# Four heads per weighted sum, 128-wide projections and three expert weight sets in a one-core image transformer

**Profiler page.** The page is one execution under the profiler, slowest core; times in us unless marked ns, Lnnn a source line. Parts: engine busy times, 40 slices in busy tenths (PEclk is TensorE's granted clock), DMA queues, the critical chain, the costliest instruction groups (busy, mean ns, idle before and its releaser), DMA issues.

```text
span 1015.4 us, 18451 instructions
## 1 busy us (share of the span) xinstructions
PE 812.7 (80%) x5952; PEld 691.5 (68%) x5953; DVE 389.6 (38%) x818; ACT 277.0 (27%) x400; POOL 393.8 (39%) x569
## 2 busy tenths in 40 slices
PE   1237678889999898988740979999999999999960
PEld 1135355666666666665430979999999999999960
DVE  3010246666666566665439811111111111111118
ACT  0012145445555555554310001111111111111110
POOL 6710124444454545444330523444334343344410
PEclk9998599999999999999855579999999999999985
DMA  7500332333343333333020227143266656465129
GB/s 209 74 5 16 71 72 71 71 72 80 74 85 83 78 82 82 70 71 72 1 124 0 75 78 207 51 140 94 92 165 191 179 151 172 121 181 167 43 66 330
DMA packets 84201, 103.25 MB, mean 102 GB/s; under 512 B 14686, under 2 KB 69838, under 8 KB 83980
## 3 DMA queue, kind: packets, MB, share of 16 engines
q1 hardware_dynamic: 75020, 84.98, 32.4%
q0 software_dynamic: 9152, 17.90, 6.5%
HBM read 139.96 MB, written 25.36 MB: 163 GB/s over the span
## 4 chain that ended last, share of the span: by engine, by line
PE 38%; DVE 6%; SPq 2%; DMA 2%; issue 1%; POOL 1%; ACT 0%; DVEq 0%; POOLq 0%
PE BK L412 14%; PE BK L401 10%; PE BK L402 10%; PE BK L380 2%; DVE hr L581 2%; PE BK L390 2%; DMA shared<-pair_rows 1%; DMA shared<-eb 1%; SPq L319 0%; DVE pixels L533 0%; SPq L325 0%; DMA shared<-x_rows,shared 0%; DVE shared L492 0%; DVE shared L525 0%; DMA pair_rows<-shared 0%
## 5 line engine op out<-in xcount | busy, mean ns | idle before, releaser
L401 PE MATMUL BK<-shared 96*128 96x128 f32 x948 | 184.9, 276 | 0.9 <-DMA shared<-eb 0.8
L402 PE MATMUL BK<-shared 97*128 97x128 f32 x948 | 184.6, 276 | 0.0
L439 ACT ACTIVATE shared<-BK 128x768 f32<-128x768 f32 x79 | 64.0, 810 | 383.9 <-PE BK L402 343.9
L412 PE MATMUL BK<-shared 128*128 128x192 f32 x948 | 167.9, 325 | 0.0
L610 POOL DMA_INDIRECT pair_rows<-shared x79 | 78.0, 987 | 216.0 <-DVE shared L563 211.7
L412 PEld LDWEIGHTS BK<-shared 128*128 128x128 f32 x948 | 152.9, 189 | 0.4 <-DMA shared<-ew 0.2
L401 PEld LDWEIGHTS BK<-shared 96*128 96x128 f32 x948 | 148.6, 192 | 1.6 <-issue 1.5
L402 PEld LDWEIGHTS BK<-shared 97*128 97x128 f32 x948 | 144.9, 193 | 0.0
L1188 DVE TENSOR_REDUCE negmax<-BK 128x6 f32<-128x1536 f32 x64 | 112.2, 1753 | 23.2 <-PE BK L828 22.0
L555 DVE COPY shared<-BK 96x256 f32<-96x256 f32 x79 | 33.3, 421 | 217.7 <-PE BK L390 184.0
L1055 ACT ACTIVATE shared<-BK 128x1536 f32<-128x1536 f32 x64 | 92.6, 1446 | 22.2 <-PE BK L849 21.6
(11 more groups left out here) (165 smaller groups left out, 1022.1 us busy)
## 6 DMA issues: line engine op xcount, KB each, us to landing
shared<-ew SPq DMA_DIRECT2D x158, 576.0 KB
shared<-qk_parts SPq DMA_DIRECT2D x112, 96.0 KB, 3.3
qk_parts<-shared SPq DMA_DIRECT2D x32, 288.0 KB, 2.8
shared<-eb SPq DMA_DIRECT2D x79, 96.0 KB
shared<-qk_parts SPq DMA_DIRECT2D x16, 288.0 KB, 3.8
shared<-qk_parts SPq DMA_DIRECT2D x16, 192.0 KB, 4.2
x_rows<-xrow SPq DMA_DIRECT2D x1, 3072.0 KB, 8.7
xrow<-pair_rows SPq DMA_DIRECT2D x8, 384.0 KB, 7.9
```

The costliest lines, as they stand in the source:

```text
L401: nc.tensor.matmul(o, w1b[p][0:KH, 0, c * P:(c + 1) * P], xtT[p][0:KH, 0, :], start=True, stop=False)
L402: last = nc.tensor.matmul(o, w1b[p][:, 1, c * P:(c + 1) * P], xtT[p][:, 1, :], start=False, stop=True)
L412: last = nc.tensor.matmul(Y[p], hT[p][:, c * P:(c + 1) * P], w2b[p][:, c, :], start=(c == 0), stop=(c == FC - 1))
L439: nc.scalar.activation(hT[p][:, :], H[p], ACT.Gelu).then_inc(s["m_gelu"], 1)
```

**Starting point.**

- median of 3 runs: 1016.4 us (1015.21 to 1021.7)
- profiled execution: time, span: 1017.24 us, 1015.4 us
- TensorE matmul busy: 812.7 us (80%)
- TensorE weight load busy: 691.5 us (68%)
- VectorE busy: 389.6 us (38%)
- ScalarE busy: 277.0 us (27%)
- GpSimd busy: 393.8 us (39%)
- down projection (L412), chain that ended last: 14% of the span
- up projection (L401 and L402), same chain: 10% and 10%

**Computes.**

```python
q, k, v = map(split_heads, jnp.split(jnp.einsum('bte,ef->btf', x, w_qkv), 3, axis=-1))
attn = softmax(jnp.einsum('bhtd,bhsd->bhts', q, k) / sqrt(16))
out = jnp.einsum('bhts,bhsd->bhtd', attn, v)          # then w_out, b_out, layer norm, h = h + y
...
gating = top-2 of softmax(x @ Wr) as a one-hot sum    # x = layernorm(h)
h = gelu(x @ W1e + b1e, approximate=False)            # W1e: 192 x 768
y = y + gating_e * (h @ W2e + b2e)                    # W2e: 768 x 192
return x + y
```

**Change tried.** In the image steps, a group of the weighted sum now has four heads (three groups per image, 128 columns), q and k are projected as three blocks of 128 columns (two in the first stage, one in the second) instead of two times two blocks of 96, the scale goes into the weights, and the second half of the step is put in another order. In the experts there are three weight sets, and the loops over tiles are unrolled. The up projection splits its 192 rows into 128 and 64: the first 128 rows have six matmuls; the last 64 rows lie twice on the partitions, weights of three 128-column blocks on the lower and of the other three on the upper 64, and their matmuls alternate between the halves, in two PSUM banks. The bias b1 leaves the matmul and is added in the Gelu, which is now six activations a tile; a small matmul at the start of the stage lays b1 out by tile. Rows are stored in DRAM with 256 columns, the last 64 repeated, and the last 64 rows of W1 are rearranged in DRAM before the image steps.

```diff
-        w1b = [late([KH + 1, 2, FF]) for p in range(2)]
-        w2b = [late([P, FC, E]) for p in range(2)]
-        b2b = [late([P, E]) for p in range(2)]
+        w1a = [late([P, FF]) for w in range(NW)]
+        w1c = [late([P, FF // 2]) for w in range(NW)]
+        w2b = [late([P, FC, E]) for w in range(NW)]
+        b2b = [late([P, E]) for w in range(NW)]
...
-        xt = [late([P, E]) for b in range(NB)]
+        xt = [late([P, 2 * P]) for b in range(NB)]
...
-        xtT = [late([KH + 1, 2, P]) for p in range(2)]
-        hT = [late([P, FF]) for p in range(2)]
+        xtT = [late([P, 2, P]) for p in range(2)]
+        after_onehot = carve(pixels, n_pixels)
...
-        H = [BK[:, 2 * p:2 * p + 2, :].rearrange("p b n -> p (b n)")[:, 0:FF] for p in range(2)]
+        H = [[BK[:, 2 * p + c // HC, c % HC * P:(c % HC + 1) * P] for c in range(FC)] for p in range(2)]
...
+            sp.wait_ge(s["st_w1c"], 32)
+
+            def chosen(t):
+                e = sp.value_load(tab[0:1, t:t + 1], min_val=0, max_val=NE - 1)
+                new = None if t < NW else sp.value_load(r_new[0:1, t:t + 1], min_val=0, max_val=1)
+                return e, new
+
+            def first(t, e, new):
+                w = t % NW
+                wait_prev(sp, s["m_s1"], t - NW + 1)
+                sp.dma_start(w1a[w][:, :], ew1[ds(e, 1), 0:P, :].rearrange("a k f -> (a k) f"), cond=new) \
+                    .then_inc(s[f"m_wa{w}"], 16)
+                sp.dma_start(w1c[w][:, :], w1c_d[ds(e, 1), :, :].rearrange("a k f -> (a k) f"), cond=new) \
+                    .then_inc(s[f"m_wa{w}"], 16)
+
...
+            def second(t, e, new):
+                w = t % NW
+                wait_prev(sp, s["m_s2"], t - NW + 1)
+                sp.dma_start(w2b[w][:, :, :], ew2[ds(e, 1), :, :].rearrange("a (c p) d -> p (a c) d", p=P),
...
                              cond=new) \
-                    .then_inc(s[f"m_wa{p}"], 16)
-                sp.dma_start(w1b[p][KH:KH + 1, 1, :], eb1[ds(e, 1), :], cond=new).then_inc(s[f"m_wa{p}"], 16)
-
...
+                    .then_inc(s[f"m_wb{w}"], 16)
+                wait_prev(sp, s["m_y"], t - NW + 1)
+                sp.dma_start(b2b[w][:, :], eb2[ds(e, 1), :].rearrange("a d -> (a d)").partition_broadcast(P),
                              cond=new) \
-                    .then_inc(s[f"m_wb{p}"], 16)
-                wait_prev(sp, s["m_y"], t - 1)
-                sp.dma_start(b2b[p][:, :], eb2[ds(e, 1), :].rearrange("a d -> (a d)").partition_broadcast(P),
-                             cond=new) \
-                    .then_inc(s[f"m_b{p}"], 16)
...
+                    .then_inc(s[f"m_b{w}"], 16)
+
+            before = chosen(0)
+            first(0, *before)
+            for t in range(1, NTILE):
+                now = chosen(t)
+                first(t, *now)
+                second(t - 1, *before)
+                before = now
+            second(NTILE - 1, *before)
...
                                             start=(c == 0 and g == 0), stop=(c == PAIRS // CG - 1 and g == CG - 1))
                 last.then_inc(s["oh_pe"], 1)
+            pe.wait_ge(s["ld_b1"], 16)
+            pe.wait_ge(s["r_hot"], 1)
+            for c in range(FC):
+                last = nc.tensor.matmul(BK[:, 1, c * NTILE:(c + 1) * NTILE], b1r[:, c * P:(c + 1) * P], b1e[:, :],
+                                        start=True, stop=True)
+            last.then_inc(s["pe_b1"], 1)
             pe.wait_ge(s["r_meta"], 1)
...
-            def up(q, r):
-                t, p = 4 * q + r, r % 2
+            def up(t):
+                p, w = t % 2, t % NW
                 pe.wait_ge(s["m_xT"], t + 1)
-                pe.wait_ge(s[f"m_wa{p}"], 64 * q + 32 * (r // 2) + 32)
+                pe.wait_ge(s[f"m_wa{w}"], 32 * (t // NW) + 32)
                 wait_prev(pe, s["m_gelu"], t - 1)
                 for c in range(FC):
-                    o = H[p][:, c * P:(c + 1) * P]
-                    nc.tensor.matmul(o, w1b[p][0:KH, 0, c * P:(c + 1) * P], xtT[p][0:KH, 0, :], start=True, stop=False)
-                    last = nc.tensor.matmul(o, w1b[p][:, 1, c * P:(c + 1) * P], xtT[p][:, 1, :],
-                                            start=False, stop=True)
+                    nc.tensor.matmul(H[p][c], w1a[w][:, c * P:(c + 1) * P], xtT[p][:, 0, :],
+                                     start=(c % HC == 0), stop=False, skip_group_check=True)
+                for c in range(HC):
+                    for h in range(2):
+                        k = slice(h * KR, (h + 1) * KR)
+                        last = nc.tensor.matmul(H[p][h * HC + c], w1c[w][k, c * P:(c + 1) * P], xtT[p][k, 1, :],
+                                                start=False, stop=True, skip_group_check=True)
                 last.then_inc(s["m_s1"], 1)
 
-            def down(q, r):
-                t, p = 4 * q + r, r % 2
+            def down(t):
+                p, w = t % 2, t % NW
                 pe.wait_ge(s["m_gelu"], t + 1)
-                pe.wait_ge(s[f"m_wb{p}"], 32 * q + 16 * (r // 2) + 16)
+                pe.wait_ge(s[f"m_wb{w}"], 16 * (t // NW) + 16)
                 wait_prev(pe, s["m_y"], t - 1)
                 for c in range(FC):
-                    last = nc.tensor.matmul(Y[p], hT[p][:, c * P:(c + 1) * P], w2b[p][:, c, :],
+                    last = nc.tensor.matmul(Y[p], hT[p][:, c * P:(c + 1) * P], w2b[w][:, c, :],
                                             start=(c == 0), stop=(c == FC - 1))
                 last.then_inc(s["m_s2"], 1)
...
-            with pe.Fori(0, (NTILE - 3) // 4) as k:
-                for j in range(4):
-                    up(*tile_at(k, j + 2))
-                    rows_T(*tile_at(k, j + 3))
-                    down(*tile_at(k, j + 1))
-            up(*tile_at(0, NTILE - 1))
-            down(*tile_at(0, NTILE - 2))
-            down(*tile_at(0, NTILE - 1))
+            rows_T(0)
+            rows_T(1)
+            up(0)
+            for t in range(1, NTILE):
+                up(t)
+                if t + 1 < NTILE:
+                    rows_T(t + 1)
+                down(t - 1)
...
+            act.wait_ge(s["dve_b1"], 1)
+            for t in range(NTILE):
+                p = t % 2
                 act.wait_ge(s["m_s1"], t + 1)
                 wait_prev(act, s["m_s2"], t - 1)
-                nc.scalar.activation(hT[p][:, :], H[p], ACT.Gelu).then_inc(s["m_gelu"], 1)
-
-            for t in range(3):
-                gelu(0, t)
-            with act.Fori(0, (NTILE - 3) // 4) as k:
-                for j in range(4):
-                    gelu(*tile_at(k, j + 3))
+                for c in range(FC):
+                    last = nc.scalar.activation(hT[p][:, c * P:(c + 1) * P], H[p][c], ACT.Gelu, bias=b1t[:, c, t:t + 1])
+                last.then_inc(s["m_gelu"], 1)
 
```

The image steps:

```diff
             def f_qk(n, which, free, done):
 
                 pe.wait_ge(free, n + 1)
-                for h in range(2):
-                    at = which * E + h * KH
-                    for c in range(2):
-                        last = nc.tensor.matmul(M0[0:KH, h * T:(h + 1) * T], wqkv[:, c, at:at + KH], x1T[:, c, :],
-                                                start=(c == 0), stop=(c == 1))
+                for c in range(QC)[STAGE[which]]:
+                    for k in range(2):
+                        last = nc.tensor.matmul(M0[:, c % 2 * T:(c % 2 + 1) * T], wqkv[:, k, c * P:(c + 1) * P],
+                                                x1T[:, k, :], start=(k == 0), stop=(k == 1))
                 last.then_inc(done, 1)
...
 
-            def a_pv(i, p, u):
-                if u == 0:
+            def a_pv(i, p, g):
+                if g == 0:
                     pe.wait_ge(s["act_v"], i + 1)
-                pe.wait_ge(s["act_exp"], U * i + u + 1)
+                pe.wait_ge(s["act_exp"], U * i + -(-GU * (g + 1) // HU))
                 for t in range(TT):
-                    for a in range(HU):
-                        last = nc.tensor.matmul(M1[32 * a:32 * a + 32, 0:T], v[p][:, t, HU * u + a, :],
-                                                pT[u % 2][:, a, t * T:(t + 1) * T],
+                    for a in range(GU):
+                        last = nc.tensor.matmul(M1[32 * a:32 * a + 32, 0:T], v[p][:, t, GU * g + a, :],
+                                                pT[:, GU * g + a, t * T:(t + 1) * T],
                                                 start=(t == 0), stop=(t == TT - 1))
                 last.then_inc(s["pe_pv"], 1)
 
...
-                    a_pv(j, 1 - p, 3)
+                    pe.wait_ge(s["act_oT"], G * j + 2)
+                    a_pv(j, 1 - p, 2)
                 if tb:
+                    wait_prev(pe, s["dve_lg"], j2)
                     f_x1T(n)
                 if clo:
...
-                    a_st(i, p, 1)
                 if ta:
                     if tb:
                         apart(pe)
                         pe.wait_ge(s["act_v"], n + 1)
                     f_xT(n2)
```

(127 more changed lines are left out.)

103 lines of the change are left out of this document (29 added, 74 removed).

**Predicted.** TensorE was taken to fill both the expert stretch and the image steps. From 1016 us, minus 53 for expert tiles, plus 10 for late weights, minus 30 for image steps, gives 943 us, range 905 to 988 us.

**Outcome.** Run time went up by 11.1%.

The changed kernel takes 1129.98 us (median of 10 runs, 1124.5 to 1136.64), against 1016.5 us before: a ratio of 1.111, 95% interval 1.108 to 1.114. The profiled execution has a span of 1129.7 us, 114.3 us more than the 1015.4 us of before.

The account below looks back on a forecast made before the run.

Parts of the forecast that it names:

- all new waits together: Image steps: new waits for exponentials, maxima and q and k round trip cut counted 46 us gain to 30.
- Image steps, the gain: Image steps: one weighted sum, one copy wait and half the key projection go, 2.9 us a step; 30 us counted.
- Expert tiles: Expert up projection: pairs of 64-row matmuls run together, saving 0.67 us a tile, 53 us over 79 tiles.
- Late weights: Expert stage: three weight sets load an expert up to three times; 10 us allowed for late weights where experts change.
- The way it could end slower: Expert stage: pairs run one after the other and some 45 weight loads land 2 us late each, 1076 us; slower 0.07.
- The 985 us: Whole kernel: the time forecast if the 64-row expert pairs do not run together, about 985 us.

**Why the prediction was wrong.**

The forecast was 943 us, 905 to 988 us, with 0.88 for faster. The time is 1130 us.

**The main cause.** The forecast counted the matmuls of the image steps and set 16 us aside for all new waits together, the maxima and the round trip of q and k through DRAM among them. That the change also lays the q and k parts out anew in DRAM, and that the loads of q depend on it, stood in no term: it was put at nothing. That was the step that failed. In the new layout the parts of q no longer follow each other, and the loads that take three and two parts at once run on about three and two of the 16 DMA engines: the DMA share stays at 0.24 to 0.09 for 8 us. The 9 KB of maxima and a part of the store of k are queued behind them and land after about 10 us, TensorE waits 8.4 us, its granted clock falls from 1.00 to 0.50 in that wait, and the step grows from 23.74 to 33.96 us. The time up to the last router logits, which holds the image steps, grew by 140 us. With q loaded part by part, and nothing else altered, the changed kernel took 1000.1 us, 130 us less; with the parts adjacent in DRAM again and the loads as they were, 998.5 us (four runs, 983 to 1000 us); and the kernel before, given only the spread layout (with its stores split for it), took 1148.0 us instead of 1018.7 us. So the layout takes the time away and brings it back, in either order of the work; that it isn't the number of stores follows from the kernel with adjacent parts, which has four of them and no long wait.

The 10.0 us between the step of the changed kernel (33.96 us) and that with q loaded by part (23.96 us) are made up of a wait for the maxima of 8.41 instead of 1.39 us (7.0 us) and of matmuls at the lower clock: the six groups of matmuls from the end of the wait through the next scores take 9.6 instead of 5.2 us, 4.4 us more (a weighted sum 1.94 instead of 1.07 us). Against that, the wait of 1.39 us for q and k before these scores falls away.

**Image steps, the gain.** I started from TensorE filling the image steps and counted 2.9 us a step off its path, 2.04 us of work and a wait of 0.85 us for a copy; of the 46 us over 16 steps I took 30 us. But TensorE did not fill them: it was busy for 21.2 of 23.5 us before. With q loaded by part the wait for the copy is gone and TensorE is busy for 19.6 of 24.15 us, 1.6 us less, and still the image stretch of that kernel is 8 us longer than before. TensorE's work did not set the length of that step; the loads of q and k did. The store of k waits for the queue that issues six loads of q (2.64 us), lands after 3.4 us, and the loads of k end 5.8 us later with the scores waiting 1.39 us for them. When the loads were left out for all images but the first two, the step fell to 21.92 us and the kernel to 964.8 us, and the image stretch became 27 us shorter than before. How much of these 27 us is the work that the change saves stays open, because the kernel before was not run without its loads. That the projection of q and its split on three engines are links of the same chain is read from the order of the work, and not shown.

The trace of before gave only a weak hint. Its scores waited for these loads 13 times, 13.1 us in all, but 5.0 us of that is one wait at the start; from 210 to 410 us, in some eight steps, it was 2.4 us, 0.3 us a step. I read it as two chains that end at about the same time, so that shortening one alone gains next to nothing; no run tests that in the kernel before.

**Expert tiles.** The mechanism was right, the size was half: I had 0.67 us a tile for pairs of 64-row matmuls that run together on the two halves, 53 us over the tiles; the tile fell by 0.33 us (4.87 to 4.54 us), the stretch by 27.3 us. Six matmuls of 64 rows on alternating halves take 0.87 us. Run three on one half and then three on the other, they take 1.19 us, the tile 4.86 us, and the kernel (with q loaded by part) 24 us more, 1024.4 instead of 1000.1 us. Full overlap would have meant about 0.6 us, half of the 1.19 us. The six of 128 rows went from 0.223 to 0.238 us each, and the transposes from 0.23 to 0.28 us. The Trainium skill, page "TensorEngine Tiling (Array Packing)", section "Theoretical Speedup", gives up to 2 times for a dimension of at most 64; here it is 1.19/0.87 = 1.37 times.

**Late weights.** The 10 us set aside for them were not needed: the up projection's matmuls waited 0.0 us in all, with DMA at up to 0.83 busy and 258 GB/s.

**The way it could end slower.** I named 64-row pairs that do not overlap and weights that land late, for 1076 us. The kernel did end slower, but neither happened; the loss came from a stage that I had booked as a gain. The 985 us that I gave for pairs that do not run together leaves out the 10 us for late weights: 943 + 53 is 996 us.

**What to carry to other kernels.**

When a change alters how a tensor lies in DRAM, write down the access pattern of every DMA that reads it, and look at the outer dimension: a merged dimension of 48 that turns into 3 x 16 can cost more than all the arithmetic that the change saves (here 130 us of 1130). A DMA share that stays low and flat while something waits for DMA (here 0.20, 0.15, 0.09) is the mark of it, and a small transfer that is suddenly late points to what was queued ahead of it. Before counting saved engine time as gained, ask what else ends at about the same time: here the loads of q and k did, and with 1.6 us less work on TensorE the step was 23.96 instead of 23.74 us.

**What the runs showed of the hardware.**

- One slow load delays its neighbours more than its own reader: in the whole execution the scores waited 14.1 us for q and k, the transposed scores 127.0 us for 9 KB of maxima that were issued 2.7 us after the loads of q. Each engine that was busy in that stretch moved about 18 to 24 GB/s.
- A DMA that is spread over all engines is as late as its latest share: of the store's and the maxima's 402 packets 312 started within 2.5 us of the store's issue, and the other 90, three engines' shares, 6.3 to 10.6 us after it.
- An idle stretch of 8.4 us (309.64 to 318.05) was enough for TensorE's granted clock to fall to 0.50, and the weighted sum after it took 1.94 instead of 1.07 us.
- fp32 matmuls of 64 rows overlap in part when neighbours use different halves and banks: 0.87 us for six, against 1.19 us with neighbours on one half and bank. Halves and banks were not varied apart.
